# Local attention layers of a macaron network on one core: the rotary sum moves from GpSimd into the PSUM accumulation of TensorE's transposes

**Profile.** One profiled execution on the slowest core, in us unless ns is written; L12 is line 12 of the kernel. 1 busy time (PEld: TensorE's weight loads), 2 busy tenths in 40 slices (PEclk: granted clock), 3 DMA queues, 4 the chain that ended last, 5 costly groups with the idle time before them and its releaser, 6 DMA issues. The chain is left out here.

```text
span 5170.8 us, 110439 instructions
## 1 busy us (share of the span) xinstructions
PE 3934.8 (76%) x39280; PEld 2903.7 (56%) x39280; DVE 4374.4 (85%) x7725; ACT 3040.4 (59%) x4888; POOL 2537.9 (49%) x1612
## 2 busy tenths in 40 slices
PE   5777777777777777767858678777787787777787
PEld 4655655656656646625535466466465565565565
DVE  8988989979979979954335399799799899898897
ACT  4765756746747747722413477477476476575575
POOL 5645646636636636611010266366366365464562
PEclk8988999989989989986978899899899998899899
DMA  1000000000000000021030000000000000000000
GB/s 47 8 23 11 7 22 12 8 27 6 7 27 7 8 25 8 8 62 26 2 74 1 33 7 7 26 8 21 13 8 20 14 8 19 15 7 22 12 7 12
DMA packets 30608, 88.57 MB, mean 17 GB/s; under 512 B 7505, under 2 KB 13649, under 8 KB 28369
## 3 DMA queue, kind: packets, MB, share of 16 engines
q1 hardware_dynamic: 29104, 80.95, 5.9%
q10 hardware_dynamic: 1152, 3.15, 0.2%
HBM read 38.72 MB, written 1.05 MB: 8 GB/s over the span
## 5 line engine op out<-in xcount | busy, mean ns | idle before, releaser
L771 POOL TENSOR_TENSOR pool<-pool 128x512 f32<-128x512 f32 x768 | 1069.1, 1413 | 968.3 <-DVE pool L869 968.3
L776 POOL TENSOR_TENSOR pool<-pool 128x1024 f32<-128x1024 f32 x384 | 1072.8, 2794 | 168.0 <-DVE pool L880 147.2
L443 PE MATMUL psum<-squares,pool 128*128 128x128 f32 x3072 | 475.4, 304 | 420.8 <-POOL pool L776 259.9
L443 PEld LDWEIGHTS psum<-squares,pool 128*128 128x128 f32 x3072 | 368.9, 153 | 587.2 <-issue 338.1
L880 DVE TENSOR_TENSOR pool<-pool 128x1024 f32<-128x1024 f32 x384 | 678.6, 1806 | 6.8
L483 PE MATMUL psum<-wqkv_hi,xs_lo 128*128 128x512 f32 x1152 | 522.2, 453 | 200.3 <-DVE pool L849 104.6
L646 ACT COPY pool<-psum 64x512 f32<-64x512 f32 x768 | 447.1, 582 | 367.1 <-PE psum L443 361.7
L474 PE MATMUL psum<-pool 128*64 128x128 f32 x6144 | 560.7, 296 | 116.7 <-ACT pool L661 116.5
L420 PE MATMUL psum<-pool 128*128 128x128 f32 x3072 | 455.4, 309 | 130.2 <-ACT pool L646 129.8
L859 DVE TENSOR_REDUCE pool<-pool 128x16 f32<-128x1024 f32 x384 | 449.9, 1210 | 88.1 <-ACT pool L685 88.0
L420 PEld LDWEIGHTS psum<-pool 128*128 128x128 f32 x3072 | 420.4, 219 | 179.4 <-ACT pool L646 167.8
(11 more groups left out here) (165 smaller groups left out, 8247.6 us busy)
## 6 DMA issues: line engine op xcount, KB each, us to landing
pool<-pool SPq DMA_DIRECT2D x192, 128.0 KB, 2.3
pool<-in_wqkv SPq DMA_DIRECT2D x12, 1536.0 KB, 6.0
k_st<-turn_st SPq DMA_DIRECT2D x8, 1536.0 KB, 21.3
pool<-in_wo SPq DMA_DIRECT2D x12, 512.0 KB, 3.6
pool<-in_w SPq DMA_DIRECT2D x12, 341.0 KB, 3.0
pool<-in_w SPq DMA_DIRECT2D x12, 192.0 KB, 2.9
rotary<-in_rotary SPq DMA_DIRECT2D x2, 1024.0 KB, 5.4
pool<-in_scale SPq DMA_DIRECT2D x12, 128.0 KB, 6.2
```

The lines of the kernel that those rows point to most:

```text
L443: last = pe.transpose(bank(7 - p % 2)[:, P * j:P * j + P], rot[:, p // 2, 2 * c:2 * c + 2, :], ident)
L771: last = g.tensor_tensor(rot[:, q, :, hd * r:hd * r + hd], qn[:, q, :, hd * (1 - r):hd * (2 - r)], tab, ALU.mult)
L776: g.tensor_tensor(rot[:, q], rot[:, q], by_cos[:, q], ALU.add).then_inc(rot_ready, 1)
```

**Timings so far.**

- median of 3 runs: 5173.48 us (5169.82 to 5185.4)
- profiled execution, its own time: 5172.85 us
- its span in the profile: 5170.8 us
- VectorE (DVE) busy: 4374.4 us, 85%
- TensorE (PE) busy: 3934.8 us, 76%
- ScalarE (ACT) busy: 3040.4 us, 59%
- GpSimd (POOL) busy: 2537.9 us, 49%
- L771, GpSimd's sine halves: 768 times, mean 1413 ns
- L776, GpSimd's sum: 384 times, mean 2794 ns
- L880, VectorE's cosine product: 384 times, mean 1806 ns
- L144, first small step of `rsqrt`, 128x32: 192 times, mean 247 ns
- L145, second small step, 128x32: 192 times, mean 1641 ns
- L443, TensorE's transposes: 3072 times; waited 259.9 us for L776

**Reference program.**

```python
def rotate_half(x):
    x1, x2 = jnp.split(x, 2, -1)
    return jnp.concatenate([-x2, x1], -1)

def attn_layer(x, Wqkv, qs, ksc, Wo):
    q, k, v = (sh(q), sh(k), sh(v))          # of x @ Wqkv
    q = l2norm(q) * qs
    k = l2norm(k) * ksc
    q = q * cos * scale + rotate_half(q) * sin * scale
    k = k * cos * inv + rotate_half(k) * sin * inv
    out = local_attention(q, k, v)           # window softmax
    return out.transpose(0, 2, 1, 3).reshape(b, n, INNER) @ Wo

for i in range(DEPTH):
    x = attn_layer(shift_tokens(x), Wqkv[i], ...) + x
    x = ffn_layer(shift_tokens(x), ln_g[i], ...) + x

x = x + 0.5 * local_stack(layernorm(x))
x = x + global_attention(layernorm(x))
x = x + 0.5 * local_stack(layernorm(x))
```

**Modification.** GpSimd stops after the sine product, now in a tile `by_sin`. For each square TensorE issues two transposes into the same place in PSUM, of the cosine tile (start) and of the sine tile (added to it). TensorE waits for both products of a half instead of the sum. VectorE's cosine product waits for the transposes of the unit before, which read its buffer, instead of the sum of the unit before. The semaphore `rot_ready` goes.

```diff
@@ turned_scores (TensorE)
-                            pe.wait_ge(rot_ready, done(U, 2, 0))
+                            pe.wait_ge(sin_ready, done(U, 2, 0))
+                            pe.wait_ge(cos_ready, done(U, 2, 0))
...
-                                    pe.wait_ge(rot_ready, done(U, 2, 1))
+                                    pe.wait_ge(sin_ready, done(U, 2, 1))
+                                    pe.wait_ge(cos_ready, done(U, 2, 1))
                                 if p >= 2:
                                     pe.wait_ge(t_out, done(U, 4, p - 2))
                                 for j in range(4):
                                     c = 4 * (p % 2) + j
-                                    last = pe.transpose(bank(7 - p % 2)[:, P * j:P * j + P],
-                                                        rot[:, p // 2, 2 * c:2 * c + 2, :], ident)
+                                    o = bank(7 - p % 2)[:, P * j:P * j + P]
+                                    pe.matmul(o, by_cos[:, p // 2, 2 * c:2 * c + 2, :], ident,
+                                              start=True, stop=False, is_transpose=True)
+                                    last = pe.matmul(o, by_sin[:, p // 2, 2 * c:2 * c + 2, :], ident,
+                                                     start=False, stop=True, is_transpose=True)
                                 last.then_inc(t_ready, 1)
@@ step (GpSimd)
-                                        last = g.tensor_tensor(rot[:, q, :, hd * r:hd * r + hd],
+                                        last = g.tensor_tensor(by_sin[:, q, :, hd * r:hd * r + hd],
                                                                qn[:, q, :, hd * (1 - r):hd * (2 - r)], tab, ALU.mult)
                                     last.then_inc(sin_ready, 1)
-                                    g.wait_ge(sin_ready, done(U, 2, q))
-                                    g.wait_ge(cos_ready, done(U, 2, q))
-                                    g.tensor_tensor(rot[:, q], rot[:, q], by_cos[:, q], ALU.add).then_inc(rot_ready, 1)
@@ step (VectorE)
                                 v.wait_ge(qn_ready, done(U, 2, 1))
-                                v.wait_ge(rot_ready, done(U - 1, 2, 1))
                                 for q in range(2):
+                                    v.wait_ge(t_ready, done(U - 1, 4, 2 * q + 1))
                                     tab = turn[:, bass.ds(t, 1), q, :].broadcast_to([P, HEADS, DH])
                                     v.tensor_tensor(by_cos[:, q], qn[:, q], tab, ALU.mult).then_inc(cos_ready, 1)
```

More of the change, by code:

```diff
@@ L61, in macaron_program @@
         sq_ready, qn_ready, cos_ready = sem("sq_ready"), sem("qn_ready"), sem("cos_ready")
-        sin_ready, rot_ready, turn_ready = sem("sin_ready"), sem("rot_ready"), sem("turn_ready")
+        sin_ready, turn_ready = sem("sin_ready"), sem("turn_ready")
         t_ready, t_out, v_out = sem("t_ready"), sem("t_out"), sem("v_out")
@@ L98, in macaron_program @@
                        xc_ready, diag_ready, xn_ready, hid_ready, x_ready, var_step, aff_step],
-            "gpsimd": [lo_ready, w_hi, w_split, sin_ready, rot_ready, turn_ready, k_kept],
+            "gpsimd": [lo_ready, w_hi, w_split, sin_ready, turn_ready, k_kept],
         }
@@ L270, in window_half @@
             by_cos = cut(2, HEADS, DH)
-            rot = cut(2, HEADS, DH)
+            by_sin = cut(2, HEADS, DH)
             ss = cut(2 * HEADS)
```

**Predicted.** VectorE was taken to bound the local layers, busy 18.08 of 18.25 us a steady unit. Gains of 60 to 95 us in steady units and 35 to 60 at layer starts and ends, together about 125, gave 5050 us, range 4950 to 5140.

**After the run.** Run time went down by 4.5%.

| | before | after |
|---|---|---|
| median | 5177.23 us (5169.82 to 5185.4, 4 runs) | 4943.1 us (4935.74 to 4950.76, 4 runs) |
| span of the profiled execution | 5170.8 us | 4949.0 us |
| VectorE busy | 4374.4 us | 4131.1 us |
| TensorE busy | 3934.8 us | 4091.5 us |
| GpSimd busy | 2537.9 us | 1776.3 us |

The ratio after to before is 0.9548, 95% interval 0.9522 to 0.9573: 234 us less, where 127 were forecast.

What follows compares the result with a forecast made beforehand.

Steps and rivals of the forecast that it cites:

- VectorE's small step: Steady unit, L145: held to 1.77 us by GpSimd's keys' sum; without it VectorE regains 1.5 us, perhaps 0.2 at later operations.
- The steady units: Some 156 units: 1.5 + 0.2 - 1.3 leaves about 0.4 to 0.6 us a unit, 60 to 95 us together.
- the slip: Steady unit: one GpSimd sine half of 1.3 us runs between VectorE's two cosine products, giving back part of the gain.
- The step that failed: First three units and last of each layer: sums delayed the transposes; 3 to 5 us a layer, 35 to 60 over twelve.
- two terms: Gains of 60 to 95 us in steady units and 35 to 60 us at layers' first three and last units.
- 16 more transposes a unit: TensorE, each unit: some 2.2 us more work, less a wait of 0.98; the 1.2 us mostly fit.
- the loop through TensorE and ScalarE: Steady units: this loop bears a period of roughly 17.2 us, by estimate.
- The low end of the range: Steady units: nothing slips between the cosine products, the gain is 1.1 us a unit, kernel near 4950 us.
- The case of a slower kernel: Steady units: 2.6 us of keys' sine halves against 1.7 regained; 0.9 us a unit slower, near 5300 us; slower 0.09.

**Why the prediction was right in its direction and too low in its gain.**

**The main cause.** GpSimd's sums cost this kernel time because they held up VectorE, which bounds the local layers, and not because anything waited for their results. With two idle sums put back on GpSimd in every unit, as long as the real ones, which nothing reads and nobody waits for, the kernel took 5173.47 us, the time before the change (ratio 0.9998, 0.9982 to 1.0015); without them 4943.1 us. TensorE's waits for GpSimd at the transposes stayed low in it, 47.8 us over the kernel against 259.9 before the change, and that bought nothing. The clock was not the cause. The granted clock of TensorE was 0.913 on average in the profiled execution before and 0.941 after (1.00 is the level of 2.4 GHz); with the idle sums it was 0.933 and the time that of before, and with half of the transposes left out it was 0.920 and the time that of after.

**VectorE's small step.** The reciprocal square root is a chain of small steps on 128x32 elements (lines L144, L145, L152 to L154). The prediction read that the step L145, 0.2 us by nature, was held to 1.77 us by GpSimd's sum for the keys. Right: it takes 0.17 us after, 278 us less over the kernel. Steps L152 to L154 lost another 70 us of waiting.

The Trainium skill, page "SBUF — State Buffer", section "Who interferes with whom", says that VectorE and GpSimd share a pair of ports under an exclusive lock: a VectorE instruction with two inputs in SBUF, or a `tensor_scalar` in a two-port mode, and a GpSimd instruction that reads SBUF block each other for a whole instruction, while a `tensor_reduce` takes no part. The traces agree as far as they tell: the product with two SBUF inputs waited (2.39 us against 1.23), L145, a `tensor_scalar`, waited, though no trace shows its mode, and the reduction of 128x1024 took 1210 ns on average with GpSimd's sine halves beneath it before, and 1211 ns after, when the halves had ended before it in 105 of the 144 steady units.

**The steady units: the mechanism right, the gain set too low.** VectorE makes two cosine products in a unit, for queries and for keys, and the prediction had one of GpSimd's sine halves, 1.3 us, slip between them, now that no sum keeps GpSimd waiting. The mechanism was right and its size nearly: the pair went from 3.54 to 4.66 us. That is the case in 114 of the 144 steady units. In the other 30 VectorE's first product goes ahead, or meets a half that is nearly over; the pair stays at 3.5 to 3.7 us and the unit takes 16.66 us on average. The prediction put 0.4 to 0.6 us a unit, 60 to 95 us over the kernel. Measured were 0.90 us a unit, 129 us: in most units 1.60 + 0.25 - 1.12 = 0.73 (L145, the later small steps, the slip), where the prediction had 1.5 + 0.2 - 1.3, and in 27 of the 30 cheaper ones 1.4 to 1.9. That a part of the units would go without the slip was not in its sum. With the keys' sine halves made to wait for the keys' cosine product the kernel took 4788.5 us: the slip, with what hangs on it, costs 155 us (132 less in the steady units and 39 less between the last unit and the next layer, with some of it lost elsewhere). So the change gained 234 us where 389 were within reach of one more wait.

**The step that failed: the start of a layer.** The prediction gave 35 to 60 us to the first three units and the last of each layer, because there TensorE's transposes waited for the sums. It is about 82 us: the first three units together gained 5.77 us in each of twelve layers, the stretch from the last unit to the next layer 1.27 us in ten places. And the reason was another. With the idle sums, for which no transpose waits, the first three units took 47.15 us, as before the change (46.99; after 41.22). The first unit, in which TensorE began its transposes 2.9 us earlier after the change, counted from the end of the keys' cosine product, gained nothing (11.17 us before, 11.20 after). VectorE was held there too, in the second unit at more than one step. VectorE's rows in that unit of the first layer and GpSimd's beside them before the change, then VectorE's after it:

```profile
60.25 1.22 DVE L144 TENSOR_SCALAR pool<-pool 128x32 f32<-128x32 f32 x1
61.51 1.24 DVE L145 TENSOR_SCALAR pool<-pool 128x32 int32<-128x32 int32 x1
62.78 0.19 DVE L152 TENSOR_TENSOR pool<-pool 128x32 f32<-128x32 f32 x1
63.01 2.22 DVE L153 TENSOR_TENSOR pool<-pool 128x32 f32<-128x32 f32 x1
...
60.13 2.58 POOL L771 TENSOR_TENSOR pool<-pool 128x512 f32<-128x512 f32 x2
62.78 2.39 POOL L776 TENSOR_TENSOR pool<-pool 128x1024 f32<-128x1024 f32 x1
```

```profile
59.37 0.18 DVE L144 TENSOR_SCALAR pool<-pool 128x32 f32<-128x32 f32 x1
59.59 0.54 DVE L145 TENSOR_SCALAR pool<-pool 128x32 int32<-128x32 int32 x1
60.16 0.35 DVE L152 TENSOR_TENSOR pool<-pool 128x32 f32<-128x32 f32 x1
60.54 0.19 DVE L153 TENSOR_TENSOR pool<-pool 128x32 f32<-128x32 f32 x1
```

Four steps took 4.87 us before and 1.26 after. VectorE has no softmax pieces to weave in yet, so its small steps follow each other, and GpSimd's two sine halves and its sum catch three of them instead of one; after the change the halves have ended by then. In the third unit it is one step, as in a steady unit, and there is no new slip to pay: the cosine pair took 3.75 us before and 3.66 after. Averaged over the layers the small steps took 4.1 us less in the second unit and 1.9 less in the third, and these units became 3.96 and 1.84 us shorter, which is the whole gain there. I read the steady unit's hold-up correctly and did not look for the same thing at the layer's start; a recorded wait of TensorE for the sum was taken for the cost. So two terms were short of what was measured, the steady units by 34 us against the upper end of their range and this one by 22; another 23 us of the 234 lie outside both.

**TensorE.** The prediction said that 16 more transposes a unit mostly fit in beside VectorE. Right: with the cosine transposes left out the kernel took 4940.67 us against 4943.1. The estimate that the loop through TensorE and ScalarE needs about 17.2 us was wrong; it ran at 16.35 us with all transposes in it. The low end of the range, 4950 us, was the case without any slip at a gain of 1.1 us a unit, about what a limit of 17.2 leaves of 18.25. Without the slip it was 1.8 us a unit, and 4788.5 us.

**The case of a slower kernel**, in which both sine halves of the keys go ahead of VectorE's waiting cosine product, did not happen: in no unit of the traced execution did the pair take over 4.69 us, which is one half in front of each product.

**What to carry to other kernels.**

An instruction of 128x32 elements that takes 1.6 us is a hold-up, and what holds it is read from the other engine's row that ends in the same moment; moving work off GpSimd then pays even where no result of it is waited for. Look for the same hold-up in every stage, starts of layers too, before you put its cost down to a chain of waits. And where GpSimd's instructions fall can matter more than how many they are: with 2.4 us a unit of useless work in the right place the kernel was 87 us faster than without. The next place to look in this kernel is the feed-forward part, where three steps of 128x4 took 2.75, 5.58 and 4.43 us beside GpSimd's work on the next layer's weights and tables; no run here moved that work by itself.

**What the runs showed of the hardware that I had not expected.**

- Which of two engines was served first went with a few nanoseconds in their starts. In 101 of the 144 steady units after the change GpSimd's second sine half began 5 to 124 ns before VectorE's first product, and VectorE waited for all of it. In 38 units it began between 4 ns before and 21 ns after the product, and VectorE's product ran first in 25 of them, GpSimd's half in 13. The same place of the loop fell differently from layer to layer. Units with the slip lasted 17.50 us on average, those without 16.66.
- GpSimd's sum of 128x1024 float32 took 1.89 us when both inputs were the same tile and 2.37 or 2.38 us with two tiles.
- VectorE steps of 128x4 elements, 0.17 us alone, took 2.75, 5.58 and 4.43 us when each ran beside one long GpSimd instruction (2.75, 5.62 and 4.51 us).
- TensorE's float32 transposes into one place in PSUM, the second added to the first, followed each other every 0.11 us at a granted clock of 1.00 (the level of 2.4 GHz), as the plain ones did before the change (109 ns in both traces):

```profile
1160.31 0.27 PE L446 MATMUL psum<-squares,pool 128*128 128x128 f32 x1
1160.42 0.27 PE L448 MATMUL psum<-squares,pool 128*128 128x128 f32 x1
```
